# Two graph layers: ten chunks of edge features in each building iteration, none in the multiplying ones

**Profile.** The page is one execution under the profiler, slowest core; times in us unless marked ns, Lnnn a source line. Parts: engine busy times, 40 slices in busy tenths (PEclk is TensorE's granted clock), DMA queues, the critical chain, the costliest instruction groups (busy, mean ns, idle before and its releaser), DMA issues.

```text
span 3339.7 us, 63185 instructions
## 1 busy us (share of the span) xinstructions
PE 2294.7 (69%) x13918; PEld 1971.6 (59%) x13919; DVE 1714.6 (51%) x6179; ACT 938.8 (28%) x2634; POOL 2240.2 (67%) x2373
## 2 busy tenths in 40 slices
PE   1388778778778778777777356777767777665444
PEld 0376667667667667776666344666545656464444
DVE  5577245245245245154544477555765556644333
ACT  3511211211212212222222176444444444410000
POOL 6666556556556556666665776777777777777776
PEclk9755756766756756766676588888888898865555
DMA  5432544534534534544443221444334444343322
GB/s 156 114 87 80 149 111 116 151 107 121 148 103 128 149 101 128 154 116 118 114 113 103 63 62 47 129 129 129 94 95 122 129 130 122 84 127 97 88 73 72
DMA packets 525997, 372.60 MB, mean 112 GB/s; under 512 B 129432, under 2 KB 485142, under 8 KB 525602
## 3 DMA queue, kind: packets, MB, share of 16 engines
q1 hardware_dynamic: 386278, 182.23, 20.8%
q0 software_dynamic: 74496, 152.52, 16.8%
q10 hardware_dynamic: 64828, 33.67, 3.4%
HBM read 342.55 MB, written 25.67 MB: 110 GB/s over the span
## 4 chain that ended last, share of the span: by engine, by line
PE 41%; issue 17%; DVE 13%; POOL 10%; DVEq 7%; DMA 7%; ACT 3%; SPq 1%; ACTq 1%; POOLq 0%
PE bank L1553 15%; PE bank L1660 13%; POOL ring L635 10%; PE bank L1641 9%; DMA work<-h_table 4%; DVEq L1428 3%; DVE work L1362 2%; DVE work L1359 2%; DVE SS L1060 2%; DVE agg L1068 1%; PE bank L1585 1%; DVE agg L1369 1%; DVE win_a L1378 1%; PE bank L1595 1%; ACT agg L697 1%
## 5 line engine op out<-in xcount | busy, mean ns | idle before, releaser
L635 POOL DMA_INDIRECT ring<-h_table,idx x1124 | 1069.0, 951 | 639.7 <-DVE agg L1068 331.7
L635 POOL DMA_INDIRECT ring<-g_table,idx x1164 | 1101.6, 946 | 407.7 <-issue 346.0
L1553 PEld LDWEIGHTS bank<-SS,ring 128*128 128x128 f32 x4656 | 895.4, 266 | 396.3 <-issue 258.5
L1553 PE MATMUL bank<-SS,ring 128*128 128x72 f32 x4656 | 913.5, 346 | 284.7 <-DMA ring<-g_table,idx 177.8
L1068 DVE TENSOR_TENSOR agg<-agg,bank 128x72 f32 x873 | 172.3, 225 | 1023.9 <-PE bank L1553 992.4
L1660 PE MATMUL bank<-win_a,work 128*128 128x118 f32 x3528 | 507.0, 307 | 150.8 <-DMA work<-h_table 149.1
L1660 PEld LDWEIGHTS bank<-win_a,work 128*128 128x128 f32 x3528 | 479.1, 219 | 156.2 <-DMA work<-h_table 153.8
L1641 PE MATMUL bank<-work,agg 128*128 128x490 bf16 (+1 forms) x1230 | 357.5, 415 | 280.2 <-DVE work L1359 230.7
L855 ACT ACTIVATE agg<-agg 128x128 bf16<-128x128 bf16 x1230 | 394.8, 390 | 346.4 <-DVE agg L1369 297.2
L1378 DVE TENSOR_TENSOR win_a<-win_a,bank 128x490 f32 (+1 forms) x716 | 451.1, 630 | 71.5 <-PE bank L1641 67.6
L758 ACT ACTIVATE es<-ef 128x256 f32<-128x256 f32 x390 | 160.5, 412 | 813.1 <-PE bank L1650 389.5
(11 more groups left out here) (200 smaller groups left out, 1379.5 us busy)
## 6 DMA issues: line engine op xcount, KB each, us to landing
work<-h_table SPq DMA_DIRECT2D x171, 320.0 KB
work<-g_table SPq DMA_DIRECT2D x171, 320.0 KB
ef<-in_edge_attr SPq DMA_DIRECT2D x390, 128.0 KB
ring<-g_table,idx POOLq DMA_INDIRECT x1164
ring<-h_table,idx POOLq DMA_INDIRECT x1124
x_table<-work ACTq DMA_DIRECT2D x14, 448.0 KB, 2.8
g_table<-work ACTq DMA_DIRECT2D x14, 448.0 KB, 2.8
work<-x_table ACTq DMA_DIRECT2D x14, 448.0 KB
```

Of the source, the lines that this page charges most:

```text
L635: pool.indirect_dma_start(ring[0:rows, u, k * D:(k + 1) * D], None, table[:, :], bass.IndirectOffsetOnAxis(ap=idx[0:rows, par, u, k:k + 1] ...
L1553: last = mm(to, left, tiles[0:rows, k, :], start=(k == 0), stop=(k == K - 1))
```

**Old kernel.**

| what | value |
|---|---|
| time, median of three (lowest, highest) | 3341.22 us (3339.33, 3345.78) |
| the profiled execution's own time, and its span | 3341.57 us, 3339.7 us |
| busy share TensorE, weight load, VectorE, ScalarE, GpSimd | 69%, 59%, 51%, 28%, 67% |
| chain that ended last | TensorE 41%, issue 17%, VectorE 13%, GpSimd 10%, its queue of VectorE 7%, DMA 7% |
| on that chain, waits for `work` from `h_table` by DMA | 4% |
| edge feature loads, block loads of layer 0 | 390 of 128 KB, 171 of 320 KB |

**Reference program.**

```python
h = relu(layernorm(x))
m = edge_attr @ weight_edge + h[src]             # layer 0
agg = segment_sum(m, dst) * clip(deg, 1)**-0.5   # deg: edges per destination
x = x + relu(agg @ weight + bias)
h = relu(layernorm(x))
xw = h @ W                                       # layer 1, with self loops
out = segment_sum(xw[row] * dinv[row] * w * dinv[col], col)
return x + relu(out + b)
```

**Patch.** Each B takes the edge features of ten dense chunks, one beside each of its gathered chunks, and F takes none; the A iterations keep five. The order of the edge-feature items, their buffers and their semaphore counts follow. The sum of the tenth dense chunk is added behind the loop of B, and the first copy in F waits for that chunk's sum.

```diff
-    HE = 5
-    assert HE * (JA + 2 * NS) == HC
+    HA, HE = 5, 10
+    assert HA * JA + HE * NS == HC
...
-                self.mixed = kind in "ABF"
+                self.edges = {"A": HA, "B": HE}.get(kind, 0)
...
             def at(self, u):
-                return min(2 * u, u + HE) if self.mixed else u
+                return min(2 * u, u + self.edges)
...
             def hot_edges(self, u):
-                return self.mixed and u < HE
+                return u < self.edges
...
             def cold_item(b, u):
                 at = b.at(u)
-                if b.mixed and 0 < u <= HE:
+                if 0 < u <= b.edges:
                     edge_cols(b, at, b.es(u), b.chunk + u, ewin_ready, b.edge + u)
+                elif b.kind == "F" and u == 0:
+                    edge_cols(b, at, b.es(u), b.chunk + u, ewin_ready, b.edge)
                 else:
                     edge_cols(b, at, b.es(u), b.chunk + u, L0.added, b.chunk + (u - 1))
...
             def flush_items(b):
                 for u in range(U):
                     cold_item(b, u)
-                    if b.hot_edges(u):
-                        hot_item(b, u)
                     if u > 0:
                         clear(L0, b.f, u - 1)
...
             def hot_body(L, b):
...
                     cold(L, b, u, U)
+                if L is L0 and b.hot_edges(U - 1):
+                    add_edges(b.edge + (U - 1), starts[U - 1], b.chunk + U)
             def flush_body(L, b, more):
...
-                if L is L0:
-                    dve.load(starts, hmeta[0:1, bass.ds(b.edge + M_EDGE, HE)])
                 for u in range(U):
                     build(L, b.chunk + (u + 1), u + 1)
-                    if L is L0 and u > 0 and b.hot_edges(u - 1):
-                        add_edges(b.edge + (u - 1), starts[u - 1], b.chunk + u)
-                    if L is L0 and b.hot_edges(u):
-                        select_edges(b.edge + u)
...
                     cold(L, b, u, more)
-                    if L is L0 and b.hot_edges(u):
-                        edge_sums(b.edge + u, b.item + (b.at(u) + 1), b.es(u, 1))
                     apply(L, b.f, 2 * u)
                     apply(L, b.f, 2 * u + 1)
```

More of the change, by code:

```diff
@@ L81, in gnn_two_layers @@
     assert sum(UNITS_A) * JA == UA and sum(UNITS_B) == UB and JP < IT - HI
-    HE = 5
-    assert HE * (JA + 2 * NS) == HC
+    HA, HE = 5, 10
+    assert HA * JA + HE * NS == HC
     SPARE = 2
     ZEROS = sum(-(-(hi - lo) // G) for lo, hi in zip(CUTS, CUTS[1:])) + 2 * 5 + 2
-    HOT_ITEMS = U + (JA + 2 * NS) * (U + HE)
+    HOT_ITEMS = U + JA * (U + HA) + NS * (2 * U + HE)
     for n in range(2):
@@ L89, in gnn_two_layers @@
         assert used + SPARE == JP * (U // 2) + (n == 0) and (HOT_ITEMS - 1) % EF != 1
-    assert (U + HE) % EF == 0 and U % ES == 0 and JA == 2 and JP % 2 == 1
+    assert (U + HA) % EF == 0 and (2 * U + HE) % EF == 0 and U % ES == 0 and JA == 2 and JP % 2 == 1
     FS, FB, GS = 2 * U, 5, 4
@@ L388, in place @@
                 return slot, n + SPARE if slot < 2 and self.kind != "P" else n
-        HU2 = U + HE
+        IA, IBF = U + HA, 2 * U + HE
         def body_0():
@@ L395, in body_a @@
         def body_a(k):
-            return Body("A", k + 1, k * HU2 + U, U % EF, k * (HU2 // EF) + U // EF, k * HE, k * sum(UNITS_A))
+            return Body("A", k + 1, k * IA + U, U % EF, k * (IA // EF) + U // EF, k * HA, k * sum(UNITS_A))
         def body_b(f):
-            base = U + JA * HU2
-            return Body("B", f * 2 + (JA + 1), f * (2 * HU2) + base, base % EF, f * (2 * HU2 // EF) + base // EF,
-                        f * (2 * HE) + JA * HE, f * UB + UA, f)
+            base = U + JA * IA
+            return Body("B", f * 2 + (JA + 1), f * IBF + base, base % EF, f * (IBF // EF) + base // EF,
+                        f * HE + JA * HA, f * UB + UA, f)
         def body_f(f):
-            base = U + (JA + 1) * HU2
-            return Body("F", f * 2 + (JA + 2), f * (2 * HU2) + base, base % EF, f * (2 * HU2 // EF) + base // EF,
-                        f * (2 * HE) + (JA + 1) * HE, f=f)
+            base = U + JA * IA + U + HE
+            return Body("F", f * 2 + (JA + 2), f * IBF + base, base % EF, f * (IBF // EF) + base // EF,
+                        f * HE + (JA * HA + HE), f=f)
         def body_p(j):
             return Body("P", j, j * U + HC, 1, j * (U // 2))
-        assert body_f(NS - 1).j == JP - 1 and body_p(JP).item == body_f(NS - 1).item + HU2 == HOT_ITEMS
+        assert body_f(NS - 1).j == JP - 1 and body_p(JP).item == body_f(NS - 1).item + U == HOT_ITEMS
         def first_group(eng, count, grp, work):
@@ L1414, in hot_body @@
                 if L is L0:
-                    dve.load(starts, hmeta[0:1, bass.ds(b.edge + M_EDGE, HE)])
+                    dve.load(starts[0:b.edges], hmeta[0:1, bass.ds(b.edge + M_EDGE, b.edges)])
                 if L is L1:
```

**Predicted.** The prediction took TensorE's waits for late block loads, and its slower level when stalled, to cost time in nine first-layer pairs. Terms 113 + 54 + 32 - 49 gave 150 us less: 3191 us, between 3140 and 3250.

**After the run.** Run time went down by 5.2%.

The changed kernel takes 3166.67 us (median of four runs, 3161.70 to 3179.56), the kernel before 3342.50 us beside it. The ratio is 0.948, with a 95% interval of 0.9449 to 0.9511: 176 us less.

What follows compares the result with a forecast made beforehand.

Steps and rivals of the forecast that it cites:

- The idle time: TensorE's wait ahead of block products in multiplying iterations: 12.5 of 16.6 us a pair go, 113 us in all.
- The clock term: Multiplying iterations: two of three slow groups of block products, with sums beside them, regain the faster level, 54 us in all.
- The edge sums that left: Five edge sums of about 0.7 us leave each multiplying iteration of the first layer, 32 us in all.
- The price in the building iteration: Five more edge sums of 0.97 us and about 0.6 for the last addition: 5.5 us a pair, 49 lost.
- GpSimd did not cap it: GpSimd's gathers in the first layer could cap the gain, but idle 639.7 us beside 1069.0 busy.
- The slower case: Block loads arrive as late as now for their bandwidth; building iterations' 49 us exceed the 32: 3358 us, slower given 0.03.

**Why the prediction was right.**

**The main cause is the order in which the sync engine issues its loads.** In the kernel before, each pair of block loads stood in program order behind edge-feature loads whose buffers were freed only by copies that wait for the chunk just summed; a multiplying iteration lost 31.8 us of the sync engine to them, and TensorE idled 149.1 us ahead of the block products over the kernel. The change takes five of the fifteen loads of edge features out of each of these iterations, so that the early chunks have one each and no longer two ahead of their block loads, and the idle time falls to 3.0 us. With the block loads of the changed kernel held behind feature loads again, and no other engine's work altered, the kernel took 3324.2 us. With the block loads moved ahead in the kernel before, its edge work left where it was, it took 3134.8, where the kernel before took 3349.0 beside both. The prediction named this mechanism, its range of 3140 to 3250 us held the time, and its estimate of 3191 lay 24 us above the 3167 measured.

**The idle time was taken too cautiously.** The prediction kept 4 us a pair for filling the first block buffers and counted 113 of the 149 us. In fact 146 us went, because the first blocks are now issued during the building iteration's last chunk, while TensorE still has sums to do: in one pair at 436.93 us, for products that start at 441.42. This term was 33 us short, more than the whole error of the estimate. The feature loads do not run as far ahead as the prediction had it: in one multiplying iteration they still waited 7.3 us for copies, but at most 1.6 us at a time, and TensorE idled only ahead of its first group of products.

**The clock term held roughly.** The prediction counted 54 us for products and sums that leave TensorE's slower level. In the nine pairs the block products alone fell from 274.0 to 232.5 us of busy time, 41.5 us less with the same 1764 instructions. The sums beside them, 1.61 and 2.17 us in one slow stretch against 1.35 in a fast one, add about 10 us by an estimate from that one iteration. The granted clock of a multiplying iteration rose from 0.80 to 0.90. Before, the first three groups of twenty products took about 4.6 us each (granted clock 0.50 to 0.52 in the iteration read, which is the level of 1.2 GHz), each after TensorE had stood idle for 4.4 to 6.1 us; the later groups took 2.27 us at 1.00, the level of 2.4 GHz. The Trainium skill (TensorE: Matmul & The Clock Gate, section "HAM oscillation — how this bites in real kernels") describes this case: a wait for the next operand after each group of matmuls takes the clock back to the lower level, so that every group starts slow. The trace agrees for the second and third groups, by the 4.62 and 2.27 us. The first group comes straight from the building iteration, which runs at a granted clock of 0.52, and needs no wait to be slow: after the change it still took 4.62 us behind an idle time of 0.8 us in one iteration, and 4.42 us behind none in the next.

**The edge sums that left were counted too dear.** The prediction took five of about 0.7 us out of each multiplying iteration, 32 us in nine. On the chain of waits of the kernel before, an edge sum there carries 0.46 us, which for 45 of them makes 21 us, an estimate from one iteration. So the estimate of 3191 came within 24 us of the time with one term 33 us too small and this one some 11 us too large: in part its closeness is luck.

**The price in the building iteration was right.** The prediction said 5.5 us for five more edge sums and the last addition; two building iterations that were measured took 4.9 (438.70 - 373.23 = 65.5, against 60.6) and 5.5 us more. In nine pairs that is about 47 us, against 49 forecast. The multiplying iterations of the same pairs got shorter by 24.9 us on average (65.3 before; 39.2 and 41.6 after), against 22.1 forecast for the idle time, the clock and the edge sums together, and 9 x (24.9 - 5.2) = 177 us.

**GpSimd did not cap it.** The prediction held that the gathers had room. Their idle time in the first layer fell from 639.7 to 466.4 us and stayed far from none.

**The slower case did not come.** It was that the blocks would arrive as late as now for want of bandwidth, at 3358 us. The 16 DMA engines carried 169 GB/s in a multiplying iteration before at a busy share of 0.64, and 241 GB/s at 0.88 after: there was room, and the loads came late because they were asked for late. The Trainium skill (DMA: Bandwidth & Descriptors, section "Rules for kernel authors") advises to issue a DMA early and to wait late on its semaphore. The runs agree: the same transfers issued earlier were worth 214 us in the kernel before, and issued later they cost the changed kernel 158.

**What the prediction did not say:** the move of the edge work is itself a loss. The kernel before with its block loads moved ahead, five edge sums in each iteration, takes 103.2 us a pair; the changed kernel, ten and none, takes 106.8. TensorE hardly idles ahead of the block products in either (0.1 and 3.0 us over the nine pairs). Nine times 3.6 is 32 us, the difference of the medians (3166.7 and 3134.8). In the pairs read, the building iteration takes 66.1 us against 60.4, and the multiplying one 41.6 against 43.3. The change won by letting the sync engine's block loads go and paid for it with dearer edge sums. The two together, the moved edge work with the block loads put first, were not run.

**What to carry to other kernels.**

When an engine waits for a load, ask first when the load was issued, and what the issuing engine was waiting for just before. An issue that waits for a buffer holds back every load behind it in program order (here for 31.8 us of a 65.3 us iteration), so loads whose buffers are free go ahead of loads that wait on work in progress. A change that moves work may gain only because it moves that wait: try the reordering alone, which here was worth 214 us against the move's 176.

**What the runs showed of the hardware that was not expected.**

The same edge sum costs about twice as much where it was moved to. In the building iterations its eight matmuls, with their eight weight loads, show 1.04 to 1.10 us at a granted clock of 0.51 to 0.53. In the multiplying iterations of the kernel before with its block loads moved ahead they show 0.61 us behind the first group of products, of which the chain of waits carries 0.44. One chunk there takes 543.93 - 539.82 = 4.11 us with an edge sum, against 3.65 without in the changed kernel (446.01 to 449.66): 0.46 us. The building iteration pays about 1 us for one (4.9 and 5.5 us for five with the last addition).
